# A macaron block with relative attention on eight cores: new order of calls, compaction turned round, values projected once

## What was changed

Five things change. (1) The sums of the softmax are no longer spread over 128 rows by a second matrix: one product pair with the output on the moving side's place gives a tile of 128 queries by 128 outputs and 16 sums, the reciprocal is taken of 128x16, and the divided result is transposed back on TensorE and copied by ScalarE. (2) The values are projected once into one PSUM bank, which ScalarE and then VectorE read. (3) The lower part of the second half of the keys is made on POOL. (4) The queries of the last group are loaded with waits between the pieces. (5) The calls on TensorE, ScalarE and VectorE are put in a new order, with two warming matmuls instead of four at the end. The core of the diff:

```diff
-WARM_NORM, WARM_SPLIT, WARM_END = (7, 3), 8, 4
+WARM_NORM, WARM_SPLIT, WARM_END = (7, 3), 8, 2
...
+    gather = np.zeros((P, 2, P + H), np.float32)
     for h in range(H):
         quad, place, region = seat(h)
+        gather[32 * quad + SUM_ROW + place, region, P + h] = 1
         for d in range(HD):
-            spread[32 * quad + SUM_ROW + place, region, HD * h + d] = 1
             gather[32 * quad + HD * place + d, region, HD * h + d] = 1
...
         def load_queries(sp, g, pause=False):
...
+                if pause and hp:
+                    sp.wait_ge(scored, NC * (UPG * (g - 1) + 1) + 2)
                 sp.dma_start(qh[rows, g % 2]...
+                if pause:
+                    sp.wait_ge(scored, NC * (UPG * (g - 1) + hp) + NC)
                 sp.dma_start(qq[rows, g % 2], ...
...
             def project_values():
-                for n in range(2):
-                    for c in range(NC):
-                        mm = pe.matmul(ps_x[:, 512 * (2 + n) + P * c:512 * (2 + n) + P * c + P], xnT[1][:, P * c:P * c + P],
-                                       wv_sb[:], start=True, stop=True)
-                    mm.then_inc(v_done, 1)
+                for c in range(NC):
+                    mm = pe.matmul(ps_o(0)[:, P * c:P * c + P], xnT[1][:, P * c:P * c + P], wv_sb[:], start=True, stop=True)
+                mm.then_inc(v_done, 1)
...
             def compact(G):
...
-                for n, rows in enumerate((spread, gather)):
-                    for region in range(2):
-                        mm = pe.matmul(post(G, n), rows[:, region, :], o_sb[:, region, :],
-                                       start=(region == 0), stop=(region == 1))
-                    mm.then_inc(compacted, 1)
+                for region in range(2):
+                    mm = pe.matmul(post(G, 0, P + H), o_sb[:, region, :], gather[:, region, :],
+                                   start=(region == 0), stop=(region == 1))
+                mm.then_inc(compacted, 1)
+
+            def turn_attention(G):
+                pe.wait_ge(att_made, G + 1)
+                pe.transpose(post(G, 2), att[:], ident).then_inc(att_turned, 1)
...
+            def copy_attention(G):                      # ScalarE
+                act.wait_ge(att_turned, G + 1)
+                at_least(act, projected, G)
+                act.copy(attT[:], post(G, 2)).then_inc(attT_made, 1)
...
             def far_values():
-                dve.wait_ge(v_done, 2)
+                dve.wait_ge(v_done, 1)
+                dve.wait_ge(v_laid[0], 4)
...
             def invert_sums(G):
-                dve.reciprocal(rden[:], post(G, 0)).then_inc(rden_made, 1)
+                dve.reciprocal(rden[:], post(G, 0, P + H)[:, P:P + H]).then_inc(rden_made, 1)
             def attention(G):
-                dve.tensor_tensor(attT[:], post(G, 1), rden[:], ALU.mult).then_inc(att_made, 1)
+                dve.tensor_tensor(att[:].rearrange("p (h d) -> p h d", d=HD),
+                                  post(G, 0).rearrange("p (h d) -> p h d", d=HD),
+                                  rden[:].unsqueeze(2).to_broadcast([P, H, HD]), ALU.mult).then_inc(att_made, 1)
...
             lower_queries()
-            lower_keys(0)
+            lower_keys()                                # the first half of the keys alone
             left_keys(1)
             query_cast(True)
-            lower_keys(1)
             query_cast(False)
...
             later_block(0)                              # POOL
+            pool.wait_ge(k_part[1], 2)
+            pool.wait_ge(k_part[2], 1)
+            pool.tensor_tensor(kp[:, 2, HALF_S:S], k_rest[:, HALF_S:S], kp[:, 1, HALF_S:S], ALU.subtract).then_inc(k_part[2], 1)
```

More of the change, by code:

```diff
@@ L95, in small_constants @@
     return np.ascontiguousarray(np.concatenate(
-        [ident, part, own.reshape(P, -1), spread.reshape(P, -1), gather.reshape(P, -1), sel.reshape(P, -1)], axis=1))
+        [ident, part, own.reshape(P, -1), gather.reshape(P, -1), sel.reshape(P, -1)], axis=1))
 def stack_constants():
@@ L112 @@
 C_PART, C_OWN = P, P + PARTS
-C_SPREAD = C_OWN + 2 * QUAD
-C_SEL = C_SPREAD + 4 * P
+C_GATHER = C_OWN + 2 * QUAD
+C_SEL = C_GATHER + 2 * (P + H)
 SEL_K, SEL_R, SEL_N = 0, 6, 18
@@ L218, in ps_o, with post @@
             return ps_x[:, 1024:1536] if G < NC - 1 else ps_s[:, 3 * COLS:4 * COLS]
-        def post(G, i):
+        def post(G, i, n=P):
             if G == NC - 1:
                 bank = (ps_s[:, 2 * COLS:3 * COLS], ps_s[:, 0:COLS], ps_s[:, COLS:2 * COLS], ps_m)[i]
-                return bank[:, 0:P]
-            return ps_x[:, 1536 + P * i:1536 + P * (i + 1)]
+                return bank[:, 0:n]
+            return ps_x[:, 1536 + P * i:1536 + P * i + n]
         x_loaded, cst_loaded, up_loaded, down_loaded = sem("x_loaded"), sem("cst_loaded"), sem("up_loaded"), sem("down_loaded")
@@ L257, in build @@
         compacted, rden_made, att_made = sem("compacted"), sem("rden_made"), sem("att_made")
+        att_turned, attT_made = sem("att_turned"), sem("attT_made")
         projected, x2_transposed = sem("projected"), sem("x2_transposed")
@@ L266, in build @@
         out_t = out.rearrange("(t p) d -> t p d", p=P)
[L267 removed]
+        cst_loads = [(cst_sb[:, 0:C_GATHER], cst[:, 0:C_GATHER])]
         up_loads = [(w1_sb[:], w1), (b1_sb[:], b1)]
@@ L315, in cast_keys, with load_queries @@
             return copy(k2[:, pairs, HALF_S * hf:HALF_S * (hf + 1)], bank[:, pairs])
-        def load_queries(sp, g):
+        def load_queries(sp, g, pause=False):
             q = slice(P * g, P * g + P)
@@ L353, in _ @@
                 sp.wait_ge(scored, NC * UPG * (g - 1))
-                load_queries(sp, g)
+                load_queries(sp, g, pause=g == NC - 1)
             for G in range(NC):
@@ L609, in _ @@
             scores(0, (2, 3))
+            scores(1, (0, 1))
             project_later_queries()
-            scores(1, (0, 1))
             scores(1, (2, 3))
@@ L619, in _ @@
             scores(3, (2, 3))
+            spread_max(1)
             scores(4, (0, 1))
-            spread_max(1)
+            turn(2)
             scores(4, (2, 3))
+            spread_max(2)
             scores(5, (0, 1))
-            turn(2)
+            project_values()
             scores(5, (2, 3))
-            spread_max(2)
+            turn(3)
             scores(6, (0, 1))
+            spread_max(3)
+            relative(0)
             scores(6, (2, 3))
-            turn(3)
+            turn(4)
@@ L630, in _ @@
             scores(7, (0, 1))
-            spread_max(3)
-            project_values()
-            turn(4)
+            relative(1)
+            spread_max(4)
             scores(7, (2, 3))
-            spread_max(4)
+            turn(5)
             scores(8, (0, 1))
-            turn(5)
-            relative(0)
+            spread_max(5)
+            relative(2)
             scores(8, (2, 3))
+            relative(3)
+            turn(6)
+            values(0, CHUNK_HALVES[0][0])
             scores(9, (0, 1))
-            spread_max(5)
@@ L642, in _ @@
-            values(0, CHUNK_HALVES[0][0])
-            turn(6)
+            values(0, CHUNK_HALVES[0][1])
+            spread_max(6)
             scores(9, (2, 3))
+            turn(7)
             scores(10, (0, 1))
-            spread_max(6)
-            relative(1)
+            select(0)
+            spread_max(7)
             scores(10, (2, 3))
-            turn(7)
-            relative(2)
+            compact(0)
+            turn(8)
+            relative(4)
             scores(11, (0, 1))
-            spread_max(7)
@@ L653, in _ @@
-            relative(3)
-            values(0, CHUNK_HALVES[0][1])
-            turn(8)
+            spread_max(8)
             scores(11, (2, 3))
-            select(0)
-            spread_max(8)
+            turn(9)
             scores(12, (0, 1))
-            turn(9)
+            relative(5)
             scores(12, (2, 3))
-            compact(0)
+            turn_attention(0)
             spread_max(9)
+            relative(6)
+            project(0)
+            turn(10)
+            relative(7)
@@ L664, in _ @@
             scores(13, (0, 1))
+            spread_max(10)
             scores(13, (2, 3))
-            turn(10)
-            project(0)
-            relative(4)
+            turn(11)
+            values(1, CHUNK_HALVES[1][0])
             scores(14, (0, 1))
[L670 to L673, removed]
+            values(1, CHUNK_HALVES[1][1])
+            transpose_x2(0)
+            spread_max(11)
             scores(14, (2, 3))
-            transpose_x2(0)
@@ L676, in _ @@
-            scores(15, (0, 1))
[L677 to L684, removed]
+            turn(12)
+            up(0)
+            select(1)
+            spread_max(12)
+            down(0)
+            scores(15, (0, 1))
             turn(13)
-            select(1)
-            down(0)
+            compact(1)
             relative(8)
@@ L689, in _ @@
             spread_max(13)
-            compact(1)
```

(187 more changed lines are left out.)

22 lines of the change are left out of this document (10 added, 12 removed).

## What the kernel has to compute

```python
x = x + 0.5 * ffn(layernorm(x))            # 128 -> 512 -> 128, relu
h = layernorm(x)                           # (8, 512, 128), f32
q, k, v = heads(h @ W.T + b)               # 16 heads of 8
idx = clip(r[None, :] - r[:, None], -128, 128) + 128
scores = (q @ k.T + einsum('bhqd,qkd->bhqk', q, rel_k[idx])) / sqrt(8)
w = softmax(scores)
o = w @ v + einsum('bhqk,qkd->bhqd', w, rel_v[idx])
x = x + (o @ Wo.T + bo)
x = x + 0.5 * ffn(layernorm(x))            # the same ffn weights
```

## The kernel as it stood

| | before |
|---|---|
| time, median of 3 runs | 141.7 us (141.23 to 153.73) |
| profiled execution | 142.77 us, span of the slowest core 140.8 us |
| spans of the eight cores | 136.8 to 140.8 us |
| TensorE matmul (PE) | 124.3 us busy, 88% of the span |
| VectorE (DVE) | 111.5 us, 79% |
| ScalarE (ACT) | 91.6 us, 65% |
| GpSimd (POOL) | 28.0 us, 20% |
| chain that ended last | PE 78%, DVE 9%, ACT 5%, DMA 3%, issue 3% |

### Its profile

The page is one execution under the profiler, slowest core; times in us unless marked ns, Lnnn a source line. Parts: engine busy times, 40 slices in busy tenths (PEclk is TensorE's granted clock), DMA queues, the critical chain, the costliest instruction groups (busy, mean ns, idle before and its releaser), DMA issues.

```text
span 140.8 us, 6586 instructions; the slowest of 8 cores (136.8 to 140.8 us)
## 1 busy us (share of the span) xinstructions
PE 124.3 (88%) x3020; PEld 107.6 (76%) x3020; DVE 111.5 (79%) x163; ACT 91.6 (65%) x122; POOL 28.0 (20%) x47
## 2 busy tenths in 40 slices
PE   0079988889999999978999999999999999899773
PEld 0057955478999899867888998799889888787462
DVE  5387266965799999997969799999999999444822
ACT  3025916889869999897688569839957565911041
POOL 8439044203850000000000000260000016000220
DMA  4797952336993191370000000000000000000001
GB/s 106 130 268 139 313 159 60 88 88 129 219 247 84 45 172 18 84 140 9 5 5 5 5 0 5 5 5 0 5 5 23 7 5 5 5 19 5 0 0 37
DMA packets 20378, 9.31 MB, mean 66 GB/s; under 512 B 14208, under 2 KB 19840, under 8 KB 20224
## 3 DMA queue, kind: packets, MB, share of 16 engines
q1 hardware_dynamic: 20352, 8.91, 26.7%
HBM read 6.28 MB, written 2.62 MB: 63 GB/s over the span
## 4 chain that ended last, share of the span: by engine, by line
PE 78%; DVE 9%; ACT 5%; DMA 3%; issue 3%; POOL 1%; ACTq 0%; DVEq 0%; POOLq 0%
PE ps_s L437 14%; PE ps_s L430 11%; PE ps_x L479 7%; PE ps_x L501 6%; PE ps_x L451 5%; PE ps_x L459 5%; PE ps_s L566 4%; PE ps_s L442 4%; DMA weights<-x 3%; PE ps_s L479 3%; PE ps_x L575 3%; PE ps_x L553 2%; PE ps_x L528 2%; ACT weights L750 2%; PE ps_x L543 2%
## 5 line engine op out<-in xcount | busy, mean ns | idle before, releaser
L742 ACT COPY weights<-ps_s 128x1024 f32<-128x1024 f32 x32 | 31.8, 1020 | 10.3 <-PE ps_s L437 9.4
L1062 DVE TENSOR_TENSOR weights<-weights,mb 128x2048 f32<-128x2048 f32 (+1 forms) x17 | 36.8, 2174 | 0.0
L750 ACT ACTIVATE weights<-weights 128x2048 f32<-128x2048 f32 (+1 forms) x17 | 30.8, 1817 | 3.5 <-DVE weights L1062 3.5
L430 PE MATMUL ps_s<-qh,k 128*128 128x64 bf16 x512 | 25.6, 193 | 0.8 <-DVE k L315 0.5
L437 PE MATMUL ps_s<-qq,tr 128*128 128x32 bf16 x640 | 26.2, 194 | 0.0
L430 PEld LDWEIGHTS ps_s<-qh,k 128*128 128x128 bf16 x512 | 21.0, 98 | 3.7 <-issue 1.2
L437 PEld LDWEIGHTS ps_s<-qq,tr 128*128 128x128 bf16 x640 | 22.4, 100 | 0.0
L1038 DVE TENSOR_TENSOR mtmp<-weights 128x1024 f32<-128x1024 f32 x15 | 18.3, 1217 | 1.8 <-ACT weights L742 1.6
L1310 POOL TENSOR_TENSOR rstd<-var,minus_half 128x1 f32<-128x1 f32 x4 | 2.6, 654 | 82.1 <-DVE var L1086 82.1
L1053 DVE TENSOR_REDUCE top<-ps_x 128x4 f32<-128x512 f32 x16 | 10.9, 682 | 2.8 <-PE ps_x L451 2.8
L501 PE MATMUL ps_x<-weights,tv 128*32 128x64 f32 x640 | 12.0, 221 | 0.2 <-ACT weights L750 0.2
(11 more groups left out here) (145 smaller groups left out, 186.6 us busy)
## 6 DMA issues: line engine op xcount, KB each, us to landing
tv<-relv_ext SPq DMA_DIRECT2D x1, 1536.0 KB, 10.0
qq<-stack_q SPq DMA_DIRECT2D x6, 256.0 KB, 5.2
stack_q<-weights SPq DMA_DIRECT2D x6, 192.0 KB, 3.5
qh<-stack_q SPq DMA_DIRECT2D x6, 128.0 KB, 4.5
weights<-stk SPq DMA_DIRECT2D x1, 576.0 KB, 7.9
stack_q<-weights SPq DMA_DIRECT2D x6, 96.0 KB, 2.5
w_sb<-w SPq DMA_DIRECT2D x2, 256.0 KB, 4.5
stack_q<-weights SPq DMA_DIRECT2D x3, 128.0 KB, 2.7
```

The lines of the kernel that those rows point to most:

```text
L430: pe.matmul(bank[:, 2 * UQ * a:2 * UQ * (a + 1)], k2[:, a, P * c:P * c + P], qh[:, g % 2, 2 * a:2 * a + 2, UQ * j:UQ * j + UQ], start=(a = ...
L742: act.copy(dst, src).then_inc(evacuated, 1)
L750: act.activation(v, v, ACT.Exp, scale=SCALE).then_inc(exped, 1)
L1062: dve.tensor_tensor(v, v, m, ALU.subtract).then_inc(shifted, 1)
```

## A guess before measuring

TensorE was taken to bound the middle, a chain of single steps the end. Savings of 0.9, 0.6, 0.7, 0.4 and 1.1, together 3.7 us from about 141.5, less 0.7, gave 138.5 us, range 135.8 to 142.0.

## Measured

New time over old: 0.9862, so faster.

| | before | after |
|---|---|---|
| undisturbed executions | 141.23 to 142.37 us (6) | 139.23 to 140.72 us (6) |
| ratio to before, 95% interval | | 0.9862 [0.9818, 0.9905] |
| median over all 13 executions | 153.6 us | 151.41 us |
| profiled execution, span of the slowest core | 142.77, 140.8 us | 139.9, 137.8 us |
| spans of the eight cores | 136.8 to 140.8 us | 135.8 to 137.8 us |

The kernel became 1.4% faster. Seven of the 13 executions of each kernel ran with a low TensorE clock on one die or both and took about 151 to 155 us, so the medians over all executions stand there; the ratio is taken from the others.

What follows compares the result with a forecast made beforehand.

Steps and rivals of the forecast that it cites:

- faster by over 2%: Whole kernel: the outcome held likeliest, chance 0.54, against 0.37 for within 2% and 0.09 for slower.
- a loss of 0.7 us: Whole kernel: every engine's order changes and VectorE, with little room, gives some gain back; 0.7 us taken off the savings.
- The middle goes at the pace of TensorE, so work that leaves it comes off one for one: From 70 to 88 us: TensorE is busy throughout, so work leaving it shortens the kernel about one for one.
- The value projection, 0.9 us: In the middle: values were projected twice, 1.79 us; projecting them once takes 0.9 us less.
- Compaction, 0.3 us a group and 0.5 in the tail: Two products instead of four, against one more transpose: 0.3 us less in two groups before the tail, 0.5 in it.
- The 1.43 us wait ahead of the first values, 0.7 us: Before the first values: the wait goes at least partly, as values are projected two units earlier; 0.7 us counted.
- The start, 0.4 us: At the start: VectorE's second key split, 0.48 us on the chain, goes to idle POOL; 0.4 us less.
- The tail, 1.1 us: After the last values: reciprocals give 1.4 us, compaction 0.5, against a transpose, a copy and hand-overs; net 1.1 us.

## Afterwards

### Why the prediction was right in direction and too large

The measured ratio to the kernel before is 0.9862 [0.9818, 0.9905], about 2.0 us; forecast were 3.0 us (138.5 from 141.5). The executions that the ratio is taken from, 139.2 to 140.7 us, lie in the range of 135.8 to 142.0, but "faster by over 2%" was held likeliest and it is 1.4%. Below, "the middle" is the stretch from the first scores matmul to the last values matmul, and "the tail" what follows.

**The main cause.** What made the kernel faster is the new order of the calls together with the cheaper steps, not the cheaper steps by themselves. With every part of the change in the old order (the new transpose and copy placed close ahead of each output projection) the kernel took 1.0233 times [1.0162, 1.0304] the time before, its middle 97.9 to 99.0 us and its tail at least 14.1 us; in the new order it takes 0.9862, with a middle of 95.1 to 95.7 us and a tail of 12.7 to 13.3 us. The prediction booked the order as a loss of 0.7 us; it is the gain's condition. Two gains come in that order: the tail, 0.9 us in the mean of the cores, and the middle, 1.3 us. The middle's gain hangs on the waits between the loads of the last group's queries: with those loads in one burst again, and all else as changed, the middle of the profiled execution took 96.7 us in the mean of the cores, as in the kernel before, and the kernel 0.9900 times [0.9862, 0.9938] the time before. Whether the new order would gain as much with the old steps was not tried.

**"The middle goes at the pace of TensorE, so work that leaves it comes off one for one": failed.** It was read from TensorE being busy for 18.0 of 18 us while VectorE was busy for 16.1. But VectorE is in the same loop, through the maxima. With the values projected once in the old order, TensorE had 0.77 us less to do and waited 0.78 us more for VectorE, and the middle stayed at 95.81 us, on the one core without other waits. In the changed kernel TensorE's own work from the first scores to the last values fell by 1.0 us, although group 2's compaction of 0.7 us was moved in there, and its waits rose from 0.8 us to between 1.2 and 1.6 us.

The Trainium skill, "Trainium Kernel Development and Optimization", section "Performance Expectations", calls matmul busy time a bad measure of how close a kernel is to its roofline, because matmuls are pipelined. Here the busy time misled for another reason, which the 95.81 us that stayed show: the loop with VectorE.

**The value projection, 0.9 us: the work was sized right** (1.79 to 0.97 us), but in the old order it was worth nothing: with it alone and the loads spaced the ratio was 1.0022 [0.9983, 1.0061].

**Compaction, 0.3 us a group and 0.5 in the tail: sized about right as work** (0.98 to 0.62 us a group in the mean, against a transpose of 0.11 to 0.14 us in the middle), but its price was left out: the division must now go to TensorE, ScalarE and TensorE again before the residual. Turned compaction alone, in the old order, made the middle 1.2 us longer and the tail 0.2 us, with VectorE standing still for 1.4 us.

**The 1.43 us wait ahead of the first values, 0.7 us: gone, for another reason.** The prediction put its end down to the earlier projection of the values. The trace of the kernel before already speaks against that: the wait lies behind the first of the 64 values matmuls, which have no semaphore between them, so the values had been laid out by then.

```profile
62.28 0.30 PE L479 MATMUL ps_x<-weights,v_pad 128*32 128x128 f32 x1
64.01 1.95 PE L479 MATMUL ps_x<-weights,v_pad 128*32 128x128 f32 x63 [1.43 <-issue]
```

It goes with the burst of loads of group 3's queries: with the burst put back into the changed kernel a wait of 0.4 to 2.0 us returned on all eight cores near 64 us, again inside a row of matmuls that wait for no operand. With waits put between the pieces of those loads in the kernel before, and nothing else changed, the wait was gone on all cores of the profiled execution, and the time stayed (0.9991 [0.9954, 1.0027]), as did the mean span of a core (138.6 us in both). So what the profile shows as 1.43 us was worth nothing alone, and why is open. In three other kernels in the old order such waits came back on some or all cores in spite of the spaced loads, 0.3 to 1.2 us at a time.

**The start, 0.4 us: failed.** VectorE lost its 0.48 us, but the step behind it, the copy of the keys, now waits 0.63 us for TensorE, which has eight warming products and the keys' stacking in line. From the stacked queries to the first scores it is 0.1 us. The two paths were nearly equal, and only one was shortened.

**The tail, 1.1 us: the number right at full clock, the mechanism only in part.** It fell from 13.9 to 12.7 us on three cores. But the prediction added it up from the cheaper steps, and with these in the old order the tail took 14.1 to 14.3 us at full clock; it is shorter only in the new order, which puts group 2's compaction ahead of the last values. On the five other cores of the profiled execution the granted clock fell to its lower level behind a wait of 0.79 us, and 13.2 to 13.3 us remained; the mean gain is 0.9 us. Three warming products in that wait kept the clock on all cores of one profiled execution and gave a ratio of 0.9822 [0.9768, 0.9876]; as the intervals overlap, that is likely and not shown.

So of the 3.0 us, by the mean of the cores: the start gave -0.1 instead of 0.4, the middle 1.3 instead of 1.5 (0.9, 0.6 and 0.7, less the 0.7 taken off), the tail 0.9 instead of 1.1. The start is the largest miss of the three. That the middle came out near its number is luck. With nothing but the loads spaced, the kernel before had a middle of 95.8 us, so 0.9 us of the 1.3 is the wait that went, for another reason than the forecast one, and 0.4 us is left for the cheaper steps and the new order, where the sum had 0.8 (0.9 and 0.6, less 0.7).

### What to carry to other kernels

Where two engines feed each other in a loop, neither one's busy share says what a shorter step is worth: look for the next thing that the freed engine will wait for, and when that was ready before. A cheaper step with more hand-overs needs other work put between its ends, so such a step and the order of the calls are one change. With a metric over several cores, look at every core first: a wait in one profile of the slowest core may be worth nothing over many executions, and taking it away only helps as far as the next core allows.

### What was not expected of the hardware

With a burst of loads at a DMA share of 0.40 to 0.55 TensorE stood for up to 2.04 us in a row of matmuls that waited for no data, and one of the 16 KB packets of the instruction queue came 7.4 us after the one ahead of it; with the same loads spread out it came after 4.7 us and TensorE did not wait. The granted clock fell to its lower level on some cores of one execution and not on others, with the same instructions and the same waits ahead; in the three forms of the tail that cost 0.5, 1.3 and 2.5 us (13.2 against 12.7, 15.2 against 13.9, and 16.7 against 14.1 us).
